# Fp32 expert feed-forward with the core's own tokens stationary and the expert weights moving on two column halves

## The chip, the cores and the metric

The kernel runs on the 8 cores of one Trainium2 chip, one program per core, with no traffic between the cores. Its time is the device time of the slowest core in microseconds (us). Each core has TensorE (PE; its weight loads are shown as PEld), VectorE (DVE), ScalarE (ACT), GpSimd (POOL) and the queue engine SyncE (SP), which here only issues DMAs.

## What is computed

Each of 8 sequences has 56 tokens of width 256. The reference adds a cross-attention over 1500 context keys (16 heads) and then a mixture-of-experts feed-forward block; both work on normalised tokens:

```python
x = x + xattn(layernorm(x), ctx, mask)
h = layernorm(x)
scores = sigmoid(h @ gate_w)                 # 64 experts, the best 6 out of 4 of 8 groups
y = sum over chosen e of w_e * (silu(h @ w_gate[e]) * (h @ w_up[e])) @ w_down[e]   # F = 96
x = x + y + (silu(h @ ws_gate) * (h @ ws_up)) @ ws_down
```

An expert takes at most CAP = 48 tokens in token order over all sequences, so each core needs the choices of all 448 tokens, and for that it computes the attention of all 8 sequences. The feed-forward values it computes only for its own 56 tokens, for all 64 experts, and weighs those that were not chosen with zero.

## The kernel before

**Batches.** The loop on each engine runs over u = 0 to 7, one sequence each, its own first, and in each over three chunks of 125 keys. PE computes the scores of the next chunk (L1242, four row tiles of 32 partitions), then what `side(u, hc)` asks for (hc = 0 to 5, two per chunk), then the weighing of the values of this chunk (`weigh_products`, L1251: eight matmuls of 112 columns, of 64 stationary columns each, so alternately into the lower and the upper 64 PSUM partitions). Among the sides are the projections of the next sequence's keys (L1224) and values (L1233), the output projection of a finished token tile (L1300), and the jobs described next. ACT computes exponentials (`exps`), sums the head of the context (`sum_head`), rounds it (`context_hi`) and empties the banks. DVE clips (`clip`, L912), divides (`save_output`, `attention_output`, L937) and does the layernorms and the routing of each token tile (`token_delta`, `token_moments`, `token_first`, `token_second`, `route`). POOL computes inverse roots (`token_roots`, L449), the low part of the context (`context_lo`) and block-diagonal queries.

**Gate and up.** `gate_up(job)` is cut into 17 jobs. Job 0 is the shared expert; each other job takes one 768 KB piece of weights from `w_raw` (a ring of four) and makes 12 matmuls at L1343, with a 128x128 block of weights stationary and the 56 own tokens (`ownT`) moving. `JOB_STEPS_OF` puts 15 jobs into the loop, at u = 2 (hc 4, 5), u = 3 to 6 (hc 0, 4, 5) and u = 7 (hc 0). The last two pieces (`LATE_JOBS`) come behind the loop. ACT copies each result to `h_gu` (`gate_up_saved`, L624), which is feature-major: features on partitions, tokens along the columns.

**The tail.** Behind the loop DVE finishes the attention of sequence 7 and takes the token tiles 3 and 4 through `token_first`, `token_second` and `route`. ACT applies silu (L733) and POOL multiplies gate by up (`hidden_part`, L531). When the last choice (`pick`) is known, PE counts the places (L1489), DVE makes the weights, DVE and ACT repeat each over 32 features (L1175, L773), PE turns them (L1506) and DVE weighs the hidden values (`weigh_hidden`, L1181).

**Down.** The first two of 16 groups are plain fp32 matmuls (L1520). For the other 14 both operands are split into a high and a low part of fp32r: the weights by `split_hi` on ACT (L744) and `split_lo` on POOL (L536) or DVE (L1198), through a ring of seven, and the hidden values by `hidden_hi` (ACT) and `hidden_lo` (DVE). Their matmuls (L1533) have 112 stationary columns, high and low side by side, and a last one with `both` (L1538) adds the two halves. SP issues all loads in one order written by hand; the loads of the down weights into the ring `w_raw` wait for gate and up jobs by `gu_psum`.

## Time and profile before

| | us |
|---|---|
| median of 3 runs (222.29 to 225.6) | 223.76 |
| the profiled execution | 225.22 |
| its span on the slowest core (core 0) | 223.2 |
| spans of all cores | 217.1 to 223.2 |
| PE / DVE / ACT / POOL busy | 175.6 / 157.0 / 95.0 / 57.3 |
| HBM read | 33.82 MB |

Busy time is the union of an engine's instructions. Every fp32 matmul is shown as two records with a weight load each, so "x24" at L1343 is one job of 12 matmuls; an fp32r matmul is one record. The granted clock of TensorE is either 1.00 (2.4 GHz) or 0.50 (1.2 GHz), and a number between is a mean over a stretch. A chain piece runs up to the start of the next one; a timeline line runs to the end of the last instruction merged in it.

### The profile page before, as it was taken

What the parts mean: (1) busy time and instruction counts of PE and PEld (TensorE: products, weight loads), DVE (VectorE), ACT (ScalarE), POOL (GpSimd) and SP (SyncE); (2) the same over time, 40 slices, a digit from 0 to 9 for tenths busy, and PEclk for the clock granted to TensorE, in tenths of its full rate; (3) what the DMA queues carried; (4) which work ended last, traced back from release to release, by engine and by line L of the source; (5) the groups of instructions that cost most, each with busy time, mean ns of one, the idle gap of its engine ahead of it and who ended that gap; (6) DMA issues with size and microseconds to landing.
All of it is one profiled execution on the core that took longest, in us unless ns stands there. A gap on an engine that the chain in (4) does not pass through costs nothing.

```text
span 223.2 us, 4243 instructions; the slowest of 8 cores (217.1 to 223.2 us)
## 1 busy us (share of the span) xinstructions
PE 175.6 (79%) x1620; PEld 153.7 (69%) x1620; DVE 157.0 (70%) x436; ACT 95.0 (43%) x148; POOL 57.3 (26%) x55
## 2 busy tenths in 40 slices
PE   0477859949849999999999999999613480979983
PEld 0476748837738998999999999999411370865881
DVE  3743753499698499958399467465898989869490
ACT  2327544625424636344724543422540180644630
POOL 4324101090041040041040040100073477512150
PEclk9999695996976999999999999999955555555999
DMA  6894459995350376397376017307693003003000
GB/s 133 163 291 136 115 159 308 341 338 235 106 169 3 106 245 213 105 314 282 101 231 270 32 30 274 128 0 278 207 351 153 3 6 137 1 13 128 3 0 18
DMA packets 11016, 34.20 MB, mean 153 GB/s; under 512 B 1978, under 2 KB 5248, under 8 KB 10992
## 3 DMA queue, kind: packets, MB, share of 16 engines
q1 hardware_dynamic: 10150, 33.70, 45.2%
q10 hardware_dynamic: 842, 0.18, 1.2%
q8 instruction: 14, 0.23, 0.5%
q14 instruction: 10, 0.08, 0.1%
HBM read 33.82 MB, written 0.06 MB: 152 GB/s over the span
## 4 chain that ended last, share of the span: by engine, by line
PE 49%; DVE 19%; POOL 2%; ACT 1%; issue 1%; DVEq 0%; ACTq 0%
PE PS L1343 18%; PE PS L1251 7%; PE PS L1224 6%; PE PS L1233 5%; PE PS L1242 5%; DVE biased L992 3%; PE PS L1520 2%; DVE room_r L1198 2%; DVE xn L834 2%; DVE rden L937 2%; PE PS L1533 1%; PE PS L1300 1%; ACT room_r L744 1%; POOL rstd L449 1%; DVE stats L823 1%
## 5 line engine op out<-in xcount | busy, mean ns | idle before, releaser
L1343 PE MATMUL PS<-ownT,w_raw 128*128 128x56 f32 x384 | 50.0, 293 | 0.0
L1343 PEld LDWEIGHTS PS<-ownT,w_raw 128*128 128x128 f32 x384 | 48.8, 209 | 0.8
L592 ACT ACTIVATE room_p<-PS,sc_bias,sc_scale 125x896 f32<-125x896 f32 (+1 forms) x24 | 26.3, 1097 | 34.1 <-PE PS L1242 34.1
L449 POOL TENSOR_TENSOR rstd<-var_eps,neg_half 112x1 f32<-112x1 f32 (+2 forms) x13 | 8.9, 685 | 99.8 <-DVE var_eps L829 99.8
L1224 PE MATMUL PS<-room_r,room_w 128*128 128x376 f32 x96 | 25.4, 413 | 8.7 <-POOL room_r L464 4.6
L1251 PE MATMUL PS<-room_p,v_sb 125*64 125x112 f32 (+1 forms) x384 | 26.0, 281 | 4.5 <-DVE room_p L912 2.3
L1224 PEld LDWEIGHTS PS<-room_r,room_w 128*128 128x128 f32 x96 | 20.4, 238 | 10.3 <-POOL room_r L464 5.0
L1251 PEld LDWEIGHTS PS<-room_p,v_sb 125*64 125x64 f32 (+1 forms) x384 | 20.5, 147 | 8.6 <-issue 4.2
L1233 PE MATMUL PS<-room_w,room_r 128*125 128x256 f32 (+1 forms) x144 | 23.1, 309 | 0.0
L912 DVE TENSOR_SCALAR room_p<-room_p 125x896 f32<-125x896 f32 (+1 forms) x24 | 20.6, 857 | 3.0 <-ACT room_p L592 2.7
L1242 PE MATMUL PS<-q_bd,k_sb 32*125 32x112 f32 (+1 forms) x384 | 18.9, 316 | 2.9 <-ACT room_p L592 1.4
L1233 PEld LDWEIGHTS PS<-room_w,room_r 128*125 128x125 f32 (+1 forms) x144 | 19.9, 204 | 1.5 <-ACT k_sb L583 0.4
L464 POOL TENSOR_TENSOR room_r<-room_x,room_r 128x752 fp32r<-128x752 f32 x7 | 12.4, 1774 | 28.5 <-ACT room_r L580 28.4
L1242 PEld LDWEIGHTS PS<-q_bd,k_sb 32*125 32x125 f32 (+1 forms) x384 | 14.4, 205 | 7.2 <-issue 3.0
L572 ACT ACTIVATE room_x<-room_x 128x1125 f32<-128x1125 f32 x16 | 18.2, 1139 | 2.2 <-DMA room_x<-in_head 2.2
L624 ACT COPY room_a<-PS 128x336 f32<-128x336 f32 x16 | 7.0, 438 | 22.5 <-PE PS L1343 22.5
L583 ACT ACTIVATE k_sb<-PS,bk_sb 128x376 f32<-128x376 f32 x16 | 9.2, 575 | 13.1 <-PE PS L1224 9.6
L937 DVE SCALAR_TENSOR_TENSOR rden<-room_b 32x112 f32<-32x112 f32 x32 | 11.3, 354 | 0.6
L1300 PE MATMUL PS<-woT,aoT 128*112 128x256 f32 (+1 forms) x20 | 6.2, 439 | 6.9 <-DVE aoT L944 6.9
L880 DVE TENSOR_TENSOR v_sb<-PS,bv_bc 125x512 f32<-125x512 f32 x8 | 5.5, 689 | 7.4 <-PE PS L1233 7.3
L1214 PE MATMUL PS<-ident,xn 112*128 112x112 f32 (+1 forms) x10 | 2.1, 301 | 10.6 <-DVE xn L834 6.4
L1214 PEld LDWEIGHTS PS<-ident,xn 112*128 112x128 f32 (+1 forms) x10 | 1.3, 165 | 11.9 <-DVE xn L834 11.9
(157 smaller groups left out, 268.6 us busy)
## 6 DMA issues: line engine op xcount, KB each, us to landing
w_raw<-in_wgu SPq DMA_DIRECT2D x16, 768.0 KB, 5.3
room_x<-in_head SPq DMA_DIRECT2D x16, 562.5 KB, 5.2
w_raw<-in_wd SPq DMA_DIRECT2D x4, 768.0 KB, 5.0
room_x<-in_tail SPq DMA_DIRECT2D x8, 375.0 KB, 6.7
room_x<-in_wd SPq DMA_DIRECT2D x2, 768.0 KB, 8.2
room_p<-in_wd SPq DMA_DIRECT2D x2, 768.0 KB, 6.0
x_sb<-in_x SPq DMA_DIRECT2D x1, 448.0 KB, 12.2
room_a<-in_wq SPq DMA_DIRECT2D x1, 256.0 KB, 3.0
```

Of the source, the lines that this page charges most:

```text
L449: nc.gpsimd.tensor_tensor(rstd[0:rows, i0:i1], var_eps[0:rows, i0:i1], neg_half[0:rows, i0:i1], ALU.pow).then_inc(rstd_ready, 1)
L464: nc.gpsimd.tensor_tensor(cT_lo[:, v % 2], ctx_tail[:, v % TAILS], cT_hi[:, v % 2].bitcast(F32), ALU.subtract).then_inc(cT_ready, 1)
L572: nc.scalar.activation(ctx_head[:, k % 2], ctx_head[:, k % 2], ACT.Copy, accum_out=head_sum[:, b, k:k + 1]).then_inc(head_summed, 1)
L583: nc.scalar.activation(k_sb[:, buf, j], PS[:, j, 0:KP], ACT.Identity, bias=bk_sb[:, j:j + 1]).then_inc(ready, 1)
L592: return nc.scalar.activation(p[0:rows].rearrange("p r j x -> p r (j x)"), score_banks(rows), ACT.Exp, bias=sc_bias[0:rows, b, chunk:chunk ...
L912: ins = nc.vector.tensor_scalar(p, p, EXP_MIN, EXP_MAX, ALU.max, ALU.min)
L937: ins = nc.vector.scalar_tensor_tensor(out=rden[rows], in0=d, scalar=1e-8, in1=d, op0=ALU.mult, op1=ALU.add)
L1224: ins = mm(PS[:, j, 0:KP], w, c, start=(i == 0), stop=(i == len(terms) - 1))
L1233: ins = mm(dst, x, w, start=(i == 0), stop=(i == len(terms) - 1))
L1242: ins = mm(score_banks(rows)[:, r, j * PR:(j + 1) * PR], k_sb[tile, buf, j, keys], q_bd[tile, buf, j].rearrange("p h s -> p (h s)"), start ...
L1251: ins = mm(PS[GR * q:GR * (q + 1), O_BANK, (y * KH + j) * PR:(y * KH + j + 1) * PR], v[0:rows, j * 2 + q, y:y + 2].rearrange("p y d -> p ( ...
L1343: ins = mm(dst[:, s, u], w[:, u, k, s], ownT[:, k], start=(k == 0), stop=(k == KH - 1))
```

## The change

The feed-forward is turned round. The experts are laid in two sides of 32, side 0 and side 1, each of 8 groups of four. In `gate_up` the 56 own tokens, padded to 64 columns (`ownT`, SR = 64), are stationary and the weights move: per job four matmuls of 384 columns, side 0 into PSUM partitions 0 to 63 and side 1 into 64 to 127. The results are token-major (`gu_sb`). All 16 pieces are in the loop now: u = 7 has jobs at hc 0, 4 and 5. After silu (ACT, four parts of 768 columns) DVE, not POOL, multiplies gate by up (four `hidden_part`s of 128x768, and the shared one of 96x64); PE turns the product in 24 transposes of 128x128 (`turn_hidden`) into banks of 512 columns, and ACT copies them to `hT` (`hidden_turned`, six copies).

The weights of the experts are computed into `w_sb` by two DVE instructions of 56x32, repeated by one DVE and one ACT copy of 128x512 and turned by eight transposes of 128x128. Down is all fp32: 48 matmuls with 64 stationary columns of `hT` and 256 moving columns of weights, side 0 and side 1 in turn, into the two partition halves of one bank. The own tokens and the shared expert are added in PSUM by two further matmuls; ACT copies the upper half out, DVE adds it and SP stores. Every split, `both`, the matmul of it, and the POOL work of the tail other than the inverse roots are gone. The core of the diff:

```diff
-SPLIT_FROM = WD_GROUPS
-RING = 7
-LOW_BY_POOL = (0, 1, 2, 3, 4, 5, 6, 9, 12)
-LOW_BY_VECTOR = (7, 8, 10, 11, 13)
+SIDES, SR = 2, 64
+GROUPS = E // (SIDES * GE)
+SIDE_F = GROUPS * GE * F
+JOBS = 16
+JF = SIDE_F // JOBS
+PART = SIDE_F // FIN
+TURNS = SIDE_F // 512
-JOB_STEPS_OF = {2: (4, 5), 3: (0, 4, 5), 4: (0, 4, 5), 5: (0, 4, 5), 6: (0, 4, 5), 7: (0,)}
+JOB_STEPS_OF = {2: (4, 5), 3: (0, 4, 5), 4: (0, 4, 5), 5: (0, 4, 5), 6: (0, 4, 5), 7: (0, 4, 5)}
...
-            for p in range(2, WD_PIECES):
+            for p in (2, 3, 6, 7, 4, 5):
                 load_down(p)
...
-            split_lo(0)
-            split_lo(1)
             token_roots(NT - 2, False)
-            split_lo(2)
-            split_lo(3)
             token_roots(NT - 1, True)
             token_roots(NT - 1, False)
-            pool.wait_ge(silu_ready, 1)
-            nc.gpsimd.tensor_tensor(sh_gu[:, 0], sh_gu[:, 0], sh_gu[:, 1], ALU.mult).then_inc(hid_ready, 1)
-            for i in range(EARLY_PARTS):
-                hidden_part(i)
...
+            silu_shared()
+            for i in range(FIN):
+                silu_part(i)
+            nc.scalar.activation(warm[:], ident[0:1, 0:1], ACT.Exp)
             tokens_turned(NT - 2)
             exp_logits(NT - 2)
+            hidden_turned(0)
             tokens_turned(NT - 1)
             exp_logits(NT - 1)
+            for i in range(1, TURNS):
+                hidden_turned(i)
+            act.wait_ge(weights_ready, 2)
+            nc.scalar.copy(w_rep[:, HALF_GROUPS:], repeated_weights(1)).then_inc(wrep_late, 1)
+            act.wait_ge(y_psum, 1)
+            nc.scalar.copy(y_other, y_bank[SR:SR + S]).then_inc(y_half, 1)
...
             token_first(NT - 2)
+            dve.wait_ge(silu_ready, 1)
+            nc.vector.tensor_tensor(sh_gu[:, 0], sh_gu[:, 0], sh_gu[:, 1], ALU.mult).then_inc(hid_ready, 1)
+            token_delta(NT - 1)
             token_second(NT - 2)
-            token_delta(NT - 1)
             token_moments(NT - 1)
+            hidden_part(0)
             token_first(NT - 1)
+            hidden_part(1)
+            token_second(NT - 1)
             route(NT - 2, 0)
-            token_second(NT - 1)
+            hidden_part(2)
+            route(NT - 2, 1)
+            hidden_part(3)
+            route(NT - 2, 2)
+            for stage in range(3):
+                route(NT - 1, stage)
...
-                    for s in subs:
-                        for u in range(2):
-                            for k in range(KH):
-                                ins = mm(dst[:, s, u], w[:, u, k, s], ownT[:, k], start=(k == 0), stop=(k == KH - 1))
+                    for k in range(KH):
+                        for side in range(SIDES):
+                            ins = mm(gu_bank(job)[side * SR:(side + 1) * SR], ownT[:, k], w[:, k, side],
+                                     start=(k == 0), stop=(k == KH - 1), skip_group_check=True)
...
+            pe.wait_ge(hT_saved, TURNS)
+            mm(y_bank[0:SR], ident[0:S, 0:SR], x1_own, start=True, stop=False, skip_group_check=True)
+            mm(y_bank[0:SR], sh_gu[:, 0], sd_sb[:], start=False, stop=False, skip_group_check=True)
+            for i in range(2):
+                pe.wait_ge((wrep_ready, wrep_late)[i], 1)
+                for g in range(HALF_GROUPS):
+                    ins = turn(wT_half(i)[:, g], w_rep[:, i * HALF_GROUPS + g].rearrange("p e f -> p (e f)"), ident[:])
                 ins.then_inc(wT_psum, 1)
+            for g in range(GROUPS):
+                pe.wait_ge(h_ready, g // 2 + 1)
...
+                for c in range(SUB):
+                    for side in range(SIDES):
+                        rows = slice(side * SR, (side + 1) * SR)
+                        at = (g * SUB + c) * 128 + side * SR
+                        ins = mm(y_bank[rows], hT[:, at:at + SR], w[:, c, side], start=(side == 1 and g == 0 and c == 0),
+                                 stop=(g == GROUPS - 1 and c == SUB - 1), skip_group_check=True)
```

## Rows read from the trace of the kernel before

**Rows 1.** The page: granted clock in 40 slices of the span.

```profile
PEclk9999695996976999999999999999955555555999
```

**Rows 2.** Stretches: length, PE, PEld, DVE, ACT, POOL busy, clock, DMA share, GB/s.

```profile
60.00:76.00 16.00, 12.28 (x121) 10.45 (x120) 12.28 (x30) 6.97 (x12) 3.53 (x4) 0.79 0.29 93
...
162.95:197.20 34.25, 14.59 (x66) 12.12 (x64) 31.19 (x78) 11.69 (x19) 19.68 (x15) 0.50 0.26 92
197.20:223.20 26.00, 21.25 (x126) 16.86 (x126) 15.51 (x18) 10.68 (x16) 5.98 (x3) 0.81 0.10 35
...
76.60:162.95 86.35, 84.03 (x960) 77.55 (x959) 62.21 (x209) 39.09 (x61) 12.41 (x13) 1.00 0.52 181
```

**Rows 3.** Chain that ended last, in order: start us, us, what (xrecords).

```profile
92.26 5.30 PE PS L1343 x48
97.56 0.92 PE PS L1251 x16
...
99.11 2.82 PE PS L1343 x24
...
123.77 0.86 PE PS L1300 x4
...
167.13 0.27 DVE rden L937
...
197.34 0.43 PE PS L1489 x2
...
199.65 1.88 PE PS L1506 x16
...
202.56 5.01 PE PS L1520 x12
```

**Rows 4.** Timeline, 155 to 200 us: start, us, engine, line; idle before and its releaser.

```profile
161.97 0.99 PE L1251 MATMUL PS<-room_p,v_sb 126*64 126x112 f32 x16 [2.32 <-DVE room_p L912]
...
163.43 3.56 POOL L536 TENSOR_TENSOR room_r<-w_raw,room_r 128x768 fp32r<-128x768 f32 x2
...
164.06 3.90 DVE L937 SCALAR_TENSOR_TENSOR rden<-room_b 32x112 f32<-32x112 f32 x4
...
171.88 3.57 DVE L834 TENSOR_SCALAR xn<-x,mv,rstd 112x256 f32<-112x256 f32 x1 [0.74 <-POOL rstd L449]
...
179.58 0.48 DVE L967 SCALAR_TENSOR_TENSOR x<-room_b,rstd,x_sb 56x256 f32<-56x256 f32 x1 [0.54 <-POOL rstd L449]
...
181.62 6.70 DVE L992 TENSOR_TENSOR biased<-score,rbias_bc 112x64 f32<-112x64 f32 x1
181.76 4.72 POOL L531 TENSOR_TENSOR room_a<-room_a 128x672 f32<-128x672 f32 x3
...
189.04 0.41 DVE L834 TENSOR_SCALAR xn<-x,mv,rstd 56x256 f32<-56x256 f32 x1
...
192.25 0.22 DVE L992 TENSOR_TENSOR biased<-score,rbias_bc 56x64 f32<-56x64 f32 x1
...
193.17 1.09 DVE L997 TENSOR_TENSOR gsc<-top_g 56x8 f32<-56x8 f32 x1
...
194.88 1.15 DVE L999 TENSOR_SCALAR g_pick<-g_left 56x8 f32<-56x8 f32 x1
...
198.31 1.14 ACT L773 COPY room_b<-wtok 56x512 f32<-56x512 f32 x2 [3.71 <-DVE wtok L1172]
```

**Rows 5.** Groups of instructions by line and shape: busy us, mean ns of one, idle before.

```profile
L733 ACT ACTIVATE room_a<-room_a 128x672 f32<-128x672 f32 x4 | 2.8, 752 | 0.0
...
L1198 DVE TENSOR_TENSOR room_r<-room_p,room_r 128x768 fp32r<-128x768 f32 x2 | 1.8, 954 | 2.5 <-ACT room_r L744 2.5
```

**Rows 6.** Timeline, 200 to 224 us, the end of the program.

```profile
218.81 0.37 ACT L782 COPY x_sb<-PS 112x256 f32<-112x256 f32 x1 [4.97 <-PE PS L1533]
...
219.91 0.42 DVE L1201 TENSOR_TENSOR x_sb<-PS,x_sb 56x256 f32<-56x256 f32 x1 [2.71 <-PE PS L1538]
```

**Rows 7.** Waits of the DMA queue: in all us, times, longest us.

```profile
SPq L403 <- PE PS L1343: 41.9, 4, 19.3
```

More of the change, by code:

```diff
@@ L470, in _ @@
                                     pattern=[[-1, 128]], channel_multiplier=1).then_inc(ident_ready, 1)
-            step(nc.gpsimd.memset(both[:], 0.0))
-            for base in (0, -S):
-                step(nc.gpsimd.affine_select(out=both[:], in_=both[:], compare_op=ALU.not_equal, fill=1.0, base=base,
-                                             pattern=[[-1, S]], channel_multiplier=1))
             inverse_roots(TT, 0, 1, 1)
@@ L753, in _ @@
-            split_hi(0)
-            split_hi(1)
-            for n in (2, 3, 4):
-                split_hi(n)
+                part = slice(i * 512, (i + 1) * 512)
+                nc.scalar.copy(hT[:, part], PS[:, i]).then_inc(hT_saved, 1)
+            silu_shared()
+            for i in range(FIN):
+                silu_part(i)
+            nc.scalar.activation(warm[:], ident[0:1, 0:1], ACT.Exp)
             tokens_turned(NT - 2)
             exp_logits(NT - 2)
-            silu_shared()
-            for i in range(EARLY_PARTS):
-                silu_part(i)
@@ L763, in _ @@
-            nc.scalar.activation(warm[:], ident[0:1, 0:1], ACT.Exp)
+            hidden_turned(0)
             tokens_turned(NT - 1)
             exp_logits(NT - 1)
-            gate_up_saved(LATE_JOBS[0])
-            split_hi(5)
-            split_hi(6)
-            nc.scalar.activation(warm[:], ident[0:1, 0:1], ACT.Silu)
-            act.wait_ge(weights_ready, 1)
-            for i in range(FIN // 2, FIN):
-                nc.scalar.copy(w_rep[:, i * PER:(i + 1) * PER], repeated_weights(i)).then_inc(wrep_late, 1)
@@ L1165, in _ @@
-            for t in (NT - 2, NT - 1):
-                for stage in range(t == NT - 2, 3):
-                    route(t, stage)
-            dve.wait_ge(pos_psum, 1)
-            step(nc.vector.tensor_scalar(room_left, pos_bank, CAP - 0.5, None, ALU.is_lt))
-            nc.vector.tensor_tensor(wtok[:], wtok[:], room_left, ALU.mult).then_inc(weights_ready, 1)
-            dve.wait_ge(weights_ready, 1)
-            for i in range(FIN // 2):
-                nc.vector.tensor_copy(w_rep[:, i * PER:(i + 1) * PER], repeated_weights(i)).then_inc(wrep_ready, 1)
@@ L1202, in _ @@
+            for i in range(FIN):
+                weigh_hidden(i)
+            dve.wait_ge(y_half, 1)
+            nc.vector.tensor_tensor(y_sb, y_bank[0:S], y_other, ALU.add).then_inc(y_ready, 1)
             place_general(dve, "dve", general)
@@ L1319, in logits, with gate_up @@
                 ins.then_inc(logit_psum, 1)
-            def gate_up(job, subs=range(SUB)):
+            def gate_up(job):
                 if job_bank(job) == T_BANK:
@@ L1474, in _, with turn_hidden @@
                     branch_to_general(pe, "pe")
+            def turn_hidden(i):
+                pe.wait_ge(hid_ready, ((i + 1) * 512 - 1) // PART + 2)
+                if i == 0:
+                    pe.wait_ge(gu_saved, JOBS + 1)
+                    pe.wait_ge(exp_done, B * TC)
+                for c in range(4):
+                    ins = turn(PS[:, i, c * 128:(c + 1) * 128], gu_sb[:, 0, i * 512 + c * 128:i * 512 + (c + 1) * 128], ident[:])
+                ins.then_inc(hT_psum, 1)
             project_output(NT - 1)
@@ L1479, in _ @@
             logits(NT - 2)
-            gate_up(LATE_JOBS[0])
+            turn_hidden(0)
             turn_tokens(NT - 1)
             logits(NT - 1)
+            for i in range(1, TURNS):
+                turn_hidden(i)
             def places(t):
```

227 lines of the change are left out of this document (67 added, 160 removed).

## The prediction

> **What bounds the kernel now.** I read the page's clock row first, then the busy time by stretches, the chain that ended last, and the timeline of the tail. Three stretches come out.
>
> From 76.60 us, where the first piece of expert weights is worked, to 162.95, where the last weighing of values ends, PE is busy 84.03 of 86.35 us at full clock (97%), DVE 62.21 and ACT 39.09, and the DMA engines are taken to 0.52 [rows 2]. PE sets this stretch, and the chain runs along PE through it [rows 3]. From 162.95 to 197.20, where the last choice is made, DVE is busy 31.19 of 34.25 us and PE 14.59, at half clock [rows 2]: DVE sets it. A good part of that is not work. The same instruction takes 6.70 us beside POOL's products and 0.22 us alone, and another 3.57 and 0.41 [rows 4]. From 197.20 to the end PE is busy 21.25 of 26.00 us, at a mean clock of 0.81 [rows 2]; the clock slices show it at half until shortly before the end [rows 1].
>
> Before 76.6 us the change touches only small fills on POOL and DVE that stand beside the first loads, and I cost it at nothing.
>
> **Gate and up in the loop.** A job is now 24 records in 2.65 us (48 in 5.30) [rows 3], and what sets it is the change of the stationary block 24 times, as only 56 columns move. After the change it is four matmuls of 384 columns. An fp32 matmul of 256 columns costs 0.43 us (0.86 for two) [rows 3], 1.68 ns a column, so four cost 2.58 us one after the other: nothing would be won but for the two halves. Whether halves run side by side the trace shows at L1251, which has the same form (fp32, 64 stationary columns, lower and upper half in turn): eight matmuls of 112 columns would cost 8 x 112 x 1.68 ns = 1.51 us, and take 0.92 [rows 3]. Of that a part is the switch of array shape: a job behind L1242 costs 2.82 us, while one that follows its like costs 2.65 [rows 3], so a switch costs 0.17. The remaining 0.75 us is just four matmuls' time. So pairs overlap in full, and a job costs 2 x 384 x 1.68 ns = 1.29 us. Bounds: 1.29 and 2.58; I take 1.29, since L1251 has the same shape and dtype.
>
> Per sequence of u = 3 to 6 (three jobs) PE saves 3 x (2.65 - 1.29) = 4.08 us and pays one switch more (job at hc 0, then key projection): 3.9 us; four sequences 15.6. The one piece of u = 2 saves 1.4. At u = 7 the timeline has PE idle for 2.32 us before the last weighing, waiting for DVE's clip [rows 4]. The two jobs pulled in from the tail cost 2.6 us and fill that hole, so they cost 0.3; and as DVE sets that hole's end, the 1.4 us saved by the job at hc 0 does not move it. Sum: 15.6 + 1.4 - 0.3 = 16.7 us.
>
> Who is late next? DVE: 62.21 us of work in 86.35 - 16.7 = 69.6 us is 89%, and it works in order, with heavy sequences (two token stages and the query cleaning) beside light ones. ACT has 39.09 us [rows 2], and its bank copies grow only from 336 to 384 columns. The DMA share rises to 0.52 x 86.35 / 69.6 = 0.65, and the ring of four pieces still gives each load about one sequence of lead. I take off 0.3 us for each of the four sequences for waits on DVE or on the split of the context: the loop gains 15.4 us. Bounds: 16.7 without waits; if DVE ran the loop at its own pace with some 10% lost, it would be 11.
>
> A page's rule stands beside the switch: the Trainium skill, TensorEngine Tiling (Array Packing), Key Properties, says that changing the tiling mode drains the engine. The trace agrees, with the 0.17 us between the two costs of a job [rows 3]; without the drain the loop would gain 0.7 us more.
>
> **The DVE stretch behind the loop.** Gone from POOL are the products of hidden values and the low parts of the weights, such as the two in 3.56 us and the three in 4.72 us [rows 4]; POOL keeps only the inverse roots. Of DVE's own lines, L992 then costs 0.22 instead of 6.70, L834 0.41 instead of 3.57, L937 four times 0.27 instead of 3.90, and L997 and L999 (eight columns, an estimate by L992's 0.22 for 64) about 0.2 each instead of 1.09 and 1.15 [rows 3, 4]. That is 6.5 + 3.2 + 2.8 + 0.9 + 0.9 = 14.3 us. Two waits for a root, 0.74 and 0.54 us [rows 4], get other work put in front of them: 1.3 less. Added to DVE: four products of 768 columns, each 0.95 us by the alike subtraction at L1198 (954 ns) [rows 5], 3.8 in all, and the shared one, 0.2. And PE's output projection of the last tile (at half clock) is now waited for, 0.4, as DVE gets there sooner. Two roots now stand beside DVE products, and one must wait for the other: 0.5 each, 1.0. Net: 14.3 + 1.3 - 3.8 - 0.2 - 0.4 - 1.0 = 10.2 us.
>
> A page's rule stands beside this too: the Trainium skill, SBUF — State Buffer, Who interferes with whom, says that a DVE instruction with two SBUF inputs and a POOL instruction that reads SBUF take one port pair exclusively. The trace agrees: L992, ready at 181.62, ends as POOL's run of products ends [rows 4]. By it POOL's roots wait out whole DVE products, which is the 1.0 us already taken from the sum.
>
> What hides the rest: ACT's silu is 752 ns per 672 columns [rows 5], so four parts of 768 take 3.4 us, and run while DVE divides. The 24 transposes of the hidden values I put at 0.2 us each at half clock (one with under half as many columns is 1.88 / 16 = 0.12 [rows 3], and at 0.27 they would grow with the columns): 5 us on PE, in a stretch where DVE is busy for 24. The last eight and ACT's copies come behind the fourth product, with one routing stage of tile 3 and all three of tile 4 still to go on DVE, some 5 us. Without that cover they would cost 2 to 3 us. SP's loads of down weights, which wait 41.9 us for late jobs now [rows 7], go out before the loop's end, and its new order costs nothing.
>
> **From the last choice to the end.** Now 26.00 us [rows 2]. After:
> - last places matmul 0.43 [rows 3] and its signals, 0.6;
> - the two matmuls into `y_bank` (own tokens, shared expert), of 256 columns at half clock: 2 x 0.85 = 1.7, with L1520's 5.01 / 6 = 0.84 each [rows 3] behind them as evidence. DVE's two small instructions and the repeat by ACT, 0.6 us of 512 columns (1.14 for two) [rows 4], are in their shadow;
> - eight transposes at up to 0.2, of which the first four are on the path: 0.9;
> - the first weighing on DVE, 768 columns like L1198's 0.95 [rows 5]: 1.0;
> - down: 48 matmuls in 24 pairs. A pair is 0.43 us at full and 0.85 at half clock. The mean of 0.81 over 26.00 us means full clock for 16.1 of them, so from 207.1 on [rows 2], which agrees with the slices [rows 1]: 4.5 us into the run of L1520, which starts at 202.56 behind the shared expert's matmul of the same width, 1.0 us more [rows 3]. I take the half level for 5.8 us: 6.8 pairs, then 17.2 x 0.43 = 7.4. Together 13.2, with 0.2 to drain;
> - ACT's copy 0.37, DVE's addition 0.42 [rows 6], signals 0.2: 1.0;
> - the store and the end of the program, 223.2 - 220.33 = 2.9 [rows 6].
>
> Sum: 0.6 + 1.7 + 0.9 + 1.0 + 13.4 + 1.0 + 2.9 = 21.5 us, a gain of 4.5. Bounds for down: 10.3 at full clock throughout, 20.4 at half.
>
> **Sum.** 15.4 + 10.2 + 4.5 = 30.1 us off the profiled execution's own 225.22: 195.1. That execution lay 1.46 us above the median of the runs, 223.76, so I forecast 223.76 - 30.1 = 193.7, say 194.
>
> **Rivals.**
> - *Others take over the loop.* DVE at 89% in order, or context halves that ACT and POOL finish too late for the key projection. For it: PE was made to wait for DVE already at u = 7 [rows 4]. Against it: clips have over a chunk of slack. The loop then gains 11 or less: 198 to 202.
> - *The clock stays at half through the down products.* For it: it stayed half through 14.59 us of PE work from 162.95 on [rows 2]. Against: it rose within L1520's run, of just this width. 24 x 0.85 = 20.4 in place of 13.2: 201.
> - *The halves take turns when long streams move* (384 and 256 columns against 112). A job costs 2.58: the loop gains 0.9, loses 0.8 in switches, and the jobs at u = 7 cost 5.2 less the hole, 2.9: a loss of 2.8. Down takes 6.8 matmuls at half clock and 41.2 at 0.43: 23.5, 10.3 more. 223.76 + 2.8 - 10.2 + 5.8 = 222: no difference. Against it stands L1251.
> - *The loop's clock falls* (this one ends slower). From 60 to 76 us PE was busy 12.28 of 16.00 us and had a mean clock of 0.79, so some 6.7 us of it at half [rows 2]. If waits in the loop thin PE out to that share, each us of full-clock work that falls to half costs one more. It decides from 30 us of the loop's 68 on (84.03 - 15.8); with half of them it is 34 lost: 228. Against: PE keeps over 90% here, by the sum above.
> - *Less than forecast on DVE's and PE's path.* If the clock is up when down starts, and waits in the loop are none: 194 - 2.9 - 1.3, 190.
>
> **How the numbers follow.** Forecast 0.63 (188 to 198), others take over the loop 0.15, half clock in down 0.07, halves in turn 0.05, clock falls in the loop 0.04, better than 188 0.06. The range 187 to 202 holds about 0.85 of this. Faster by over 2% (below 219.3) 0.91, within 2% (about what a measurement of this kernel can tell from no change) 0.05, slower by over 2% 0.04.
>
> **What would show it.** A job's eight records at about 1.3 us behind their like, with pairs starting together, and the stretch from the first piece to the last weighing in 71 us (86.35 now): the first step. L992, L834 and L937 at their short durations behind the loop, and about 24 us from the last weighing to the last choice: the second. Some 21.5 us from there, with the clock at half for the first 5 to 6 us of the down run: the third. It would be wrong if a job took 2.6 us, if PE waited over 1 us a sequence for DVE, ACT or the context's low part, or if the hidden values' transposes or copies ended after the last choice.

## The result and the profile after

The changed kernel takes 202.66 us (median of 4 runs, 201.0 to 204.57), beside 224.03 for the kernel before: ratio 0.899, interval [0.890, 0.908]. The ratio and its interval are from runs outside the chip's slower state, of which the changed kernel has four (199.87 to 202.6, median 201.58), while three of the four behind 202.66 were in it. That is faster, but by 21.4 us where I had forecast 30: by the plain median just above the upper end of my range, 202, and by the ratio (0.899 x 224.03 = 201.4) just inside it. The profiled execution took 203.75, with a span of 201.6 on core 7 (195.2 to 201.6 over the cores).

First the three stretches of the sum, each the median of the eight cores: from the first gate/up matmul to the last weighing of values (the start of its last matmul), from there to the last choice, and from there to the end.

| us | before | after | gain | forecast |
|---|---|---|---|---|
| loop | 86.37 | 81.25 | 5.1 | 15.4 |
| DVE stretch | 34.38 | 22.93 | 11.4 | 10.2 |
| last choice to end | 25.75 | 20.50 | 5.3 | 4.5 |
| clock at 1.2 GHz within the loop | 0 | 6.83 | | 0 |

What lies ahead of the loop (73.3 us before, 73.2 after) did not move. Within a kernel it differs by up to 7.4 us from core to core (70.4 to 77.8 in the changed kernel; core 7, the latest, waits 9.0 us for loads of the context there, core 5 hardly), so single executions can differ by some us with no stage changed: where it matters I compare stages. The loop comes out alike in other executions, 81.1 and 81.2 us in e3 and e7 below, which do not touch it. Two of the three terms are in place; the loop is not. It shows in the stretches of core 5, whose loop is like that of the others (columns as in [rows 2]; the last line lies within the first):

```profile
70.38:151.80 81.42, 72.25 (x753) 51.63 (x752) 65.19 (x209) 39.55 (x62) 12.17 (x13) 0.96 0.56 196
...
151.80:174.70 22.90, 9.83 (x50) 7.15 (x48) 20.36 (x82) 10.21 (x18) 2.69 (x4) 0.68 0.48 155
174.70:195.20 20.50, 15.50 (x110) 9.33 (x110) 4.76 (x8) 0.99 (x2) 0.00 (x0) 0.83 0.02 7
...
98.60:102.00 3.40, 3.40 (x18) 3.40 (x18) 1.69 (x7) 1.48 (x3) 0.00 (x0) 0.52 0.17 18
```

PE was busy 84.03 of 86.35 us [rows 2]; now it is busy 72.25 of 81.42 and idle 9.2. The clock, 1.00 throughout before, has a mean of 0.96, and the last line shows where it is lost: behind 98.6 us PE works without a break at 1.2 GHz. The page (core 7) has such places too, as the 6 among the nines in the middle of the clock slices; its second line is the new gate/up group (busy us, mean ns of one record):

```profile
PEclk9999979969669699999996999999799985585899
...
L1260 PE MATMUL PS<-w_raw,ownT 128*64 128x384 f32 x128 | 23.0, 494 | 0.0
```

What does PE wait for? Its waits in the loop of core 5 (us in all, times, longest):

```profile
PE PS L1133 <- DVE xn L751: 5.5, 2, 2.8
PE PS L1170 <- DVE room_b L842: 1.7, 2, 1.5
PE PS L1170 <- DVE room_p L831: 0.9, 2, 0.6
PE PS L1219 <- DVE aoT L863: 0.6, 1, 0.6
PE PS L1143 <- POOL room_r L435: 0.3, 1, 0.3
```

These add up to 9.0 us. In the kernel before, the same list (core 7, the same stretch) has one line, the hole at u = 7 of [rows 4]:

```profile
PE PS L1251 <- DVE room_p L912: 2.3, 1, 2.3
```

The largest is L1133, the transposes of a token tile (`turn_tokens`, at hc 2 of u = 4 and u = 6), which wait 2.8 and 2.7 us for the normalised tokens `xn`. The timeline of the changed kernel, core 5, shows how that comes about:

```profile
88.28 0.94 PE L1170 MATMUL PS<-room_p,v_sb 126*64 126x112 f32 x16
...
89.10 0.72 POOL L420 TENSOR_TENSOR rstd<-var_eps,neg_half 112x1 f32<-112x1 f32 x1 [14.40 <-DVE var_eps L746]
...
89.45 2.60 DVE L831 TENSOR_SCALAR room_p<-room_p 125x896 f32<-125x896 f32 x1
...
89.79 1.51 PE L1260 MATMUL PS<-w_raw,ownT 128*64 128x384 f32 x8
89.79 1.77 POOL L435 TENSOR_TENSOR room_r<-room_x,room_r 128x752 fp32r<-128x752 f32 x1
...
91.97 0.44 DVE L840 SCALAR_TENSOR_TENSOR room_b<-PS,side_sb,o_extra 128x224 f32<-128x224 f32 x1
...
97.96 0.57 DVE L751 TENSOR_SCALAR xn<-x,mv,rstd 112x256 f32<-112x256 f32 x1 [0.74 <-POOL rstd L420]
...
98.58 0.51 PE L1133 MATMUL PS<-ident,xn 112*128 112x112 f32 x2 [2.78 <-DVE xn L751]
98.77 2.90 PE L1152 MATMUL PS<-room_w,room_r 128*125 128x256 f32 x12
```

And the same place in the kernel before, core 7:

```profile
93.47 0.63 DVE L912 TENSOR_SCALAR room_p<-room_p 125x896 f32<-125x896 f32 x1
...
95.34 0.99 PE L1251 MATMUL PS<-room_p,v_sb 126*64 126x112 f32 x16
...
96.38 0.45 DVE L921 SCALAR_TENSOR_TENSOR room_b<-PS,side_sb,o_extra 128x224 f32<-128x224 f32 x1 [2.28 <-PE PS L1251]
...
102.37 0.57 DVE L834 TENSOR_SCALAR xn<-x,mv,rstd 112x256 f32<-112x256 f32 x1 [0.74 <-POOL rstd L449]
...
103.49 0.36 PE L1214 MATMUL PS<-ident,xn 112*128 112x112 f32 x2
```

Both show a race that starts with the last weighing of a sequence. One side is a chain through DVE and POOL: `save_output`, `attention_output`, `token_second`, the inverse root, `xn`. It took 102.94 - 96.38 = 6.6 us and takes 98.53 - 91.97 = 6.6 us. The other side is what PE does up to the transposes: 103.49 - 96.33 = 7.2 us before, 95.80 - 89.22 = 6.6 now (98.58 less the wait); its job at hc 0 is 1.2 us shorter, of which small waits and the projections behind it give 0.6 back. And DVE comes late to the start. Before, its clip was over at 94.10 and it was idle for 2.28 us until the weighing ended. Now the clip begins only at 89.45, 0.23 us behind the end of the weighing where it used to begin 2.86 ahead of it, since PE's two jobs at hc 4 and 5 no longer give DVE their 2.7 us; and it meets POOL's `context_lo` and takes 2.60 us in place of 0.63. So `save_output` begins 2.75 us behind the weighing, not 0.05. The sum of that is the wait: 2.7 for the late start, 0.6 for PE's shorter side, less the 0.5 us by which DVE won before (103.49 - 102.94): 2.8 us. Neither of the two margins, 2.28 and 0.5 us, was to be seen in the list of waits of PE. Behind the wait the value projection, 1.76 us for x12 at 2.4 GHz elsewhere in this loop, takes 2.90.

The other two stretches, on core 7. DVE's from the last weighing to the last choice:

```profile
167.13 0.41 DVE L751 TENSOR_SCALAR xn<-x,mv,rstd 112x256 f32<-112x256 f32 x1
...
168.69 0.96 DVE L1079 TENSOR_TENSOR room_a<-room_a 128x768 f32<-128x768 f32 x1
...
172.25 0.41 DVE L751 TENSOR_SCALAR xn<-x,mv,rstd 56x256 f32<-56x256 f32 x1 [0.52 <-POOL rstd L420]
...
173.38 0.23 DVE L911 TENSOR_TENSOR biased<-score,rbias_bc 112x64 f32<-112x64 f32 x1
```

L911 (was L992) takes 0.23 in place of 6.70 us and L751 (was L834) 0.41 in place of 3.57 [rows 4]; the products cost the forecast 0.96, and only one root is still waited for, 0.52.

The end, as the chain that ended last (start, us, what):

```profile
182.56 0.85 PE PS L1426 x2
183.42 1.04 PE PS L1427 x2
184.46 1.06 PE PS L1431 x4
185.62 0.96 DVE hT L1115
186.63 11.38 PE PS L1444 x96
```

### The profile page after: what moved, and what is told of

Same layout as the page of the kernel before. It is cut to its first block, busy times and chain, and to the rows that moved or that the text cites. A ratio compares the mean times of both kernels' runs of the same rounds, so it can differ in the third digit from the quotient of the medians.

```text
span 201.6 us, 3712 instructions; the slowest of 8 cores (195.2 to 201.6 us)
## 1 busy us (share of the span) xinstructions
PE 151.5 (75%) x1380; PEld 113.4 (56%) x1380; DVE 138.5 (69%) x433; ACT 84.3 (42%) x133; POOL 33.3 (17%) x38
## 4 chain that ended last, share of the span: by engine, by line
DVE 26%; PE 17%; issue 10%; POOL 4%; ACT 2%; DVEq 0%; POOLq 0%
PE PS L1444 6%; PE PS L1152 3%; PE PS L1170 3%; POOL rstd L420 2%; DVE rden L856 2%; POOL room_r L435 2%; DVE rden L858 2%; DVE top_g L913 2%; DVE score L910 1%; DVE biased L911 1%; DVE v_sb L799 1%; PE PS L1260 1%; DVE room_p L831 1%; ACT room_x L513 1%; ACT room_p L533 1%
## 5 line engine op out<-in xcount | busy, mean ns | idle before, releaser
L1143 PE MATMUL PS<-room_r,room_w 128*128 128x376 f32 x96 | 24.1, 396 | 8.6 <-POOL room_r L435 5.5
L1143 PEld LDWEIGHTS PS<-room_r,room_w 128*128 128x128 f32 x96 | 19.0, 222 | 12.5 <-POOL room_r L435 7.8
L1152 PE MATMUL PS<-room_w,room_r 128*125 128x256 f32 (+1 forms) x144 | 25.4, 331 | 0.0
L831 DVE TENSOR_SCALAR room_p<-room_p 125x896 f32<-125x896 f32 (+1 forms) x24 | 22.4, 933 | 2.4 <-ACT room_p L533 2.0
L1260 PE MATMUL PS<-w_raw,ownT 128*64 128x384 f32 x128 | 23.0, 494 | 0.0
L1152 PEld LDWEIGHTS PS<-room_w,room_r 128*125 128x125 f32 (+1 forms) x144 | 21.8, 223 | 1.9 <-issue 1.0
L524 ACT ACTIVATE k_sb<-PS,bk_sb 128x376 f32<-128x376 f32 x16 | 9.2, 574 | 13.4 <-PE PS L1143 12.8
L1260 PEld LDWEIGHTS PS<-w_raw,ownT 128*64 128x64 f32 x128 | 8.2, 136 | 8.7 <-issue 7.5
L794 DVE TENSOR_SCALAR room_x<-head_sum,keep 128x2 f32<-128x2 f32 x8 | 1.8, 226 | 15.1 <-ACT room_x L513 15.0
L1133 PE MATMUL PS<-ident,xn 112*128 112x112 f32 (+1 forms) x10 | 2.2, 314 | 12.1 <-DVE xn L751 12.1
L565 ACT COPY room_a<-PS 128x384 f32<-128x384 f32 x16 | 7.7, 479 | 8.5 <-PE PS L1260 8.0
L1274 PE MATMUL PS<-aoT,room_a 128*128 128x112 f32 (+2 forms) x32 | 6.5, 365 | 3.9 <-ACT aoT L585 3.5
```

What stands on the lines that cost most here:

```text
L524: nc.scalar.activation(k_sb[:, buf, j], PS[:, j, 0:KP], ACT.Identity, bias=bk_sb[:, j:j + 1]).then_inc(ready, 1)
L831: ins = nc.vector.tensor_scalar(p, p, EXP_MIN, EXP_MAX, ALU.max, ALU.min)
L1143: ins = mm(PS[:, j, 0:KP], w, c, start=(i == 0), stop=(i == len(terms) - 1))
L1152: ins = mm(dst, x, w, start=(i == 0), stop=(i == len(terms) - 1))
L1260: ins = mm(gu_bank(job)[side * SR:(side + 1) * SR], ownT[:, k], w[:, k, side], start=(k == 0), stop=(k == KH - 1), skip_group_check=True)
```

## The experiments

Each is the changed kernel with the edit shown. Loop, DVE stretch and end are medians over the cores, defined as in the table. Where a kernel has more lines than the changed one, its line numbers are a few higher.

**e1: the token transposes later.** For the tiles 1 and 2 PE's `turn_tokens` goes from hc 2 to behind `project_values(v, 0)` at hc 3, `logits` to hc 4, and ACT's copies with them.

```diff
+                if t and hc == 3:
+                    turn_tokens(t)
+                if t and hc == 4:
+                    logits(t)
...
-                if t and hc == 2:
-                    turn_tokens(t)
-                if t is not None and hc == 3:
+                if t == 0 and hc == 3:
                     logits(t)
```

> The changed kernel with one thing moved: in the loop, for token tiles 1 and 2, TensorE's transpose of the normalised tokens goes from hc 2 to behind the value projection at hc 3, and the router's product from hc 3 to hc 4, with ScalarE's two steps moved alike. Measured in the changed kernel (medians of the cores): loop, from the first expert piece to the last weighing, 81.25 us, of which 6.83 at half clock; DVE stretch to the last choice 22.93; end 20.50. Theory A (latency of DVE's token stage): at hc 2 of even sequences TensorE waits 2.8 us twice for the normalised tokens, and the idle thins it so far that the clock falls to half twice. With later transposes these waits go and the clock stays up: 2 x 2.8 + 6.83 / 2 = 9.0 us less, loop 72 to 75 us, time near 0.865 of the kernel before. Theory B (DVE as a whole sets the loop, busy 65.2 of 81.4 us and in order): the wait turns up elsewhere, loop 79 to 81 us. Theory C (the loads set it): no change, 81 us.

Measured: 199.04 us (4 runs, 197.72 to 200.51), ratio 0.889 [0.883, 0.896]; loop 75.93, DVE stretch 23.55, end 20.65. One order of instructions is worth 5.3 us of the loop, of which the DVE stretch gives 0.6 back; that is less than theory A had expected (a loop of 72 to 75). The waits for `xn` fall from 5.5 to 2.6 us, and on seven of the eight cores the clock is at 2.4 GHz for the whole loop (core 6, with the same waits, still has 6.8 us at 1.2 GHz). Core 5, its stretch and the place of the wait:

```profile
74.00:149.90 75.90, 69.29 (x753) 48.74 (x752) 65.36 (x209) 39.17 (x62) 12.01 (x13) 1.00 0.60 208
```

```profile
99.29 1.57 PE L1154 MATMUL PS<-room_w,room_r 128*125 128x256 f32 x12
102.22 0.41 PE L1135 MATMUL PS<-ident,xn 112*128 112x112 f32 x2 [1.36 <-DVE xn L753]
```

The same 753 records keep PE busy for 69.29 us in place of 72.25: the half level of the clock cost 3.0 of the 5.3 us, the waits themselves the rest.

**e4: most of the loads made small.** Of the 16 gate/up pieces the last 12 load only 96 of 1536 columns, so they are worked partly on old weights.

```diff
-                sp.dma_start(w_raw[:, r % RAW], wgu_in[r]).then_inc(raw_loaded[r % RAW], 16)
+                part = slice(0, PIECE if r < RAW else 96)
+                sp.dma_start(w_raw[:, r % RAW, part], wgu_in[r][:, part]).then_inc(raw_loaded[r % RAW], 16)
```

> The changed kernel, but of each gate and up piece from the fifth on only 96 of 1536 columns are loaded, so TensorE works in part on older weights: 12 x 720 KB of loads are left out. Theory A and B (VectorE's latency or its work sets the loop): loop 81.25 us as before, within 0.5. Theory C (loads set it, since in the changed kernel the pieces take 7.9 us to land instead of 5.3): loop under 78 us.

Measured: 203.47 us (one run); loop 81.08, DVE stretch 22.92, end 20.21. On core 1 the DMA share in the loop falls from 0.55 to 0.30, and the loop takes 81.41 us in place of 81.37, so these loads are no part of the miss:

```profile
72.92:154.33 81.41, 72.21 (x753) 51.65 (x752) 65.19 (x209) 39.53 (x62) 12.20 (x13) 0.96 0.30 93
```

**e5 and e6: the context's high half earlier.** ACT's `context_hi(v + 1)` goes from hc 5 to hc 4, ahead of `gate_up_saved`, to get POOL's `context_lo` out of the clip's way; e6 does that on top of e1.

```diff
-                if hc == 5 and v + 1 < B:
-                    context_hi(v + 1)
...
+                if hc == 4 and v + 1 < B:
+                    context_hi(v + 1)
                 if (u, hc) in JOBS_AT:
                     gate_up_saved(JOBS_AT[u, hc])
```

> ACT writes the high half of the next sequence's context at hc 4, ahead of its copy of the gate/up bank, and no longer at hc 5; POOL's low half follows it, so it ends earlier beside DVE's clips, and the key projection finds it done. Theory A (part of the loop's lost time is the collision of POOL's low half with the clip and the wait of the key projection for it, together some 2 to 4 us): the loop falls from 81.2 to 77.5 to 79.5 us, and the waits of L1143 for POOL are gone. Rival B (only the early token transposes cost, and the rest hides behind them): the loop stays within 0.5 us of 81.2. Rival C: the gate/up copy comes later by 0.9 us and its bank is late for the next job: the loop grows by up to 1 us.

> The token transposes of tiles 1 and 2 later (as in e1, loop 75.9 us, 199.0 us in all) and the context's high half earlier (as in e5). Theory A (the two causes are separate and add up): loop 72 to 74 us, about 196 us in all, ratio to before near 0.875. Rival B (they are one and the same wait): loop 75.5 to 76, ratio 0.889 as in e1. The clock stays at 2.4 GHz in the whole loop in both.

Measured: e5 205.25 us (3 runs), loop 81.95; e6 197.79 us (4 runs, 197.28 to 199.76), ratio 0.885 [0.876, 0.893], loop 76.30. In the loop the move loses 0.7 and 0.4 us. That is the size of e5's rival C, but not its cause: on core 5 PE waits 2.4 us in place of 1.7 for `save_output`, and not for a gate/up bank. The 76.30 of e6 lies outside both of its theories. That e6 reads 1.3 us below e1 is not in its loop, and the intervals overlap. The timeline of e5, core 5, shows why nothing was won:

```profile
88.99 0.82 ACT L521 CAST room_r<-room_x 128x752 fp32r<-128x752 f32 x1 [0.93 <-issue]
...
90.06 0.72 POOL L420 TENSOR_TENSOR rstd<-var_eps,neg_half 112x1 f32<-112x1 f32 x1 [14.39 <-DVE var_eps L746]
90.40 2.61 DVE L831 TENSOR_SCALAR room_p<-room_p 125x896 f32<-125x896 f32 x1
90.75 1.78 POOL L435 TENSOR_TENSOR room_r<-room_x,room_r 128x752 fp32r<-128x752 f32 x1
```

ACT's rounding begins 17.65 us into the loop in both kernels (88.99 - 71.34 here, 88.03 - 70.38 in the changed kernel): ACT waits there for a column of the context that DVE writes (L794), so at this place the edit brought it forward by nothing. Nor would that have helped: POOL has `context_lo` behind an inverse root in its own order, and that root waits 14.4 us for DVE's variance. It is DVE that lets POOL go, just ahead of its own next clip. The edit thus left the collision of clip and `context_lo` as it was, and context and root were not changed round on POOL; e9 below gives the collision's size.

**e10: the transposes later still,** at the start of hc 4, their logits behind `project_values(v, 1)`, together with the unread matmuls of e7 (below).

```diff
+                t = finished_tile(u - 2)
+                if t and hc == 4:
+                    turn_tokens(t)
                 if hc == 4 and v < B:
                     project_values(v, 1)
+                if t and hc == 4:
+                    logits(t)
...
-                if t and hc == 2:
-                    turn_tokens(t)
-                if t is not None and hc == 3:
+                if t == 0 and hc == 3:
                     logits(t)
```

> The token transposes of tiles 1 and 2 later still: at the start of hc 4, their logits behind project_values(v, 1) of the same half chunk; and the three unread matmuls of e7 before the last places matmul. Theory A (what is left of the wait for xn, 2 x 1.3 us in e1 and e6, goes as well, and the warm clock of e7 adds up): loop 73 to 74.5 us, end 18.1, about 193.5 to 195.5 us in all, ratio near 0.868. Rival B (the wait goes to the logits, for ACT's copy, or DVE's route waits and the DVE chain sets the loop anyway): loop 75.5 to 77. The clock stays at 2.4 GHz in the loop and in down.

Measured: 199.07 us (4 runs, 198.57 to 200.73), ratio 0.888 [0.880, 0.896]; loop 78.78, end 17.39. Both theories missed: A gave 73 to 74.5 us, B 75.5 to 77. The wait for `xn` is gone from core 5's list, but it is not saved: the weighing of values waits for a clip that stands in DVE's order behind `xn`, so a wait of 1.8 to 1.9 us stands there twice:

```profile
105.72 0.99 PE L1171 MATMUL PS<-room_p,v_sb 125*64 125x112 f32 x16 [1.90 <-DVE room_p L832]
```

With stalls of 1.9 us the half level is back on some cores (3.4 us of it in the median), and the loop ends 2.9 us above e1's. So it is not one badly placed instruction alone: other instructions in DVE's order are late too.

**e11 and e13: less work on DVE.** Each clip covers two of four row tiles (half of the values stay unclipped); e13 does that on top of e1.

```diff
-                p = p_sb[0:chunk_rows(n % TC), n % 3]
+                p = p_sb[0:chunk_rows(n % TC), n % 3, 0:ROW_TILES // 2]
                 ins = nc.vector.tensor_scalar(p, p, EXP_MIN, EXP_MAX, ALU.max, ALU.min)
```

> The changed kernel with each of DVE's clips in the loop over half of the columns (two of four row tiles; the rest is left unclipped): some 15 clips of 0.63 to 2.6 us become about half as long, 6 to 8 us less work on DVE. Nothing on PE, ACT, POOL or the queues changes. Theory A (PE's idle time in the loop is DVE being late in its order, for itself and for the roots): the loop falls from 81.2 to 74 to 78 us, and the half level of the clock in it from 6.8 us to 0 to 3.4. Rival B (it is late for other reasons: loads, the ring of pieces, the context): 80.5 to 81.5.

> The token transposes as in e1 and the clips over half of the columns as in e11 (half of the values are left unclipped), nothing else. In e1 PE still waits 6.6 us of 75.9 in the loop, all for DVE or POOL, and is busy for 69.3. Theory A (that rest is DVE's load in order too): the loop falls to 71 to 73.5 us and PE's waits there to under 4 us. Rival B (the rest is the latency from one engine to the next, whatever DVE's load): 74.5 to 76. The clock stays at 2.4 GHz in the loop; the stretch behind the loop stays at 23.5 and the end at 20.5.

Measured: e11 202.08 us (one run), loop 77.96 in the median (76.5 to 81.9 over the cores, with 0 to 13.7 us of half clock); e13 193.48 us (one run), loop 73.87 on every core within 0.05, no half clock. The clips gave less than I had expected: DVE's busy time in core 5's loop falls by 3.3 us (65.19 to 61.88), not by 6 to 8. The loop falls by 3.3 (clock included) and, from e1 to e13, where both are at 2.4 GHz, by 2.1, with nothing changed but DVE's load. In e13 PE still waits 4.5 us, where I had put the bound at 4, and the loop is 0.4 above my upper bound. Its two largest waits in the loop, core 5, and its stretch:

```profile
PE PS L1135 <- DVE xn L753: 2.3, 2, 1.2
PE PS L1172 <- DVE room_b L844: 1.3, 1, 1.3
```

```profile
72.19:146.23 74.04, 69.23 (x753) 48.76 (x752) 62.09 (x209) 39.32 (x62) 12.40 (x13) 1.00 0.63 212
```

**e9: both sides on one column half,** from the fourth job and from the second group of down on. The sums of the two sides then run together, so its values are not the reference's.

```diff
-                            ins = mm(gu_bank(job)[side * SR:(side + 1) * SR], ownT[:, k], w[:, k, side],
-                                     start=(k == 0), stop=(k == KH - 1), skip_group_check=True)
+                            half = side if job <= 3 else 0
+                            ins = mm(gu_bank(job)[half * SR:(half + 1) * SR], ownT[:, k], w[:, k, side],
+                                     start=(k == 0 and (side == 0 or job <= 3)), stop=(k == KH - 1), skip_group_check=True)
...
-                        rows = slice(side * SR, (side + 1) * SR)
+                        half = side if g == 0 else 0
+                        rows = slice(half * SR, (half + 1) * SR)
```

> From the fourth job on, and in down from the second group on, the matmuls of both sides write the lower 64 partitions of their bank (the sides are thereby added up, so gate/up values and the result are not the reference's): same matmuls, same columns, same loads, but all on one column half of the array. Theory A (the price of 1.29 us a job and 0.43 us a pair comes from the two column halves running side by side): a job 2.58 us, the loop 90 to 94 us (some 13 jobs by 1.29 us more, less the idle time that they fill), down 19.5 to 24 us in place of 10.9. Rival B (the price comes from long streams alone, whatever half they use): loop 81, down 11.

Measured: 217.73 us (one run); loop 87.45, end 28.79, down 20.02 in place of 10.89. The timeline of core 5 has a clip, one job, two jobs in a row, and a quarter of down:

```profile
91.14 2.60 DVE L831 TENSOR_SCALAR room_p<-room_p 125x896 f32<-125x896 f32 x1
...
92.78 2.79 PE L1261 MATMUL PS<-w_raw,ownT 128*64 128x384 f32 x8
...
104.87 5.05 PE L1261 MATMUL PS<-w_raw,ownT 128*64 128x384 f32 x15
109.75 0.49 PE L1261 MATMUL PS<-w_raw,ownT 128*64 128x384 f32 x1
...
197.46 5.34 PE L1446 MATMUL PS<-room_p,hT 128*64 128x256 f32 x24
```

Two jobs run from 104.87 to 110.24, 5.37 us, so the second costs 5.37 - 2.79 = 2.58. In the changed kernel two cost 2.80 and one 1.51, so the second costs 1.29, and the quarter of down 2.76. The column halves are worth a factor of two in a job (2.58 to 1.29), as I had read it from L1251. The loop grows by 6.2 us, less than the 13 x 1.29 = 16.8 of added work, because DVE is in time again and nothing of the loop is at 1.2 GHz: PE is busy 84.86 of 87.40 us and the wait for `xn` is 0.7.

```profile
72.10:159.50 87.40, 84.86 (x753) 55.85 (x752) 64.29 (x209) 39.35 (x62) 12.71 (x13) 1.00 0.56 190
```

That is the kernel before in small, and the third witness for the cause: make PE slower and its waits go.

The clip line shows the collision with `context_lo` nearly by itself. The clip starts 1.08 us ahead of the end of the weighing (92.22), and `save_output` still begins 1.45 us behind it, at 93.67. With its 0.63 us the clip would have been in time, so the 0.7 us of wait left here go with the collision. By the same arithmetic, an estimate, it makes 1.9 of the 2.8 us in the changed kernel: there the clip would have ended at 90.08, and `save_output` began at 91.97.

**e2: the two halves one after the other.** The loop over `side` goes outside the loop over `k` and over `c`.

```diff
-                    for k in range(KH):
-                        for side in range(SIDES):
+                    for side in range(SIDES):
+                        for k in range(KH):
...
-                for c in range(SUB):
-                    for side in range(SIDES):
+                for side in range(SIDES):
+                    for c in range(SUB):
```

> The changed kernel with the side as the outer index in gate_up (side, then k) and in the down products (side, then c), so that two matmuls in a row go to the same partition half. If the overlap of the two halves is what makes a job 1.29 us, a job takes near 2.5 us, and the down products, 10.9 us from first to last start in the changed kernel, near 20 us. The loop has some 9 us of TensorE idle time to take 16 x 1.2 = 19 us of it, so 81.25 becomes about 90. If the array overlapped them anyway, or the time of a job were that of its moving reads, nothing changes.

Measured: 201.3 us (one run); loop 81.19, end 20.64, down 11.26. I had expected that to undo the overlap, with a loop of about 90 us and down near 20, and it didn't. More on it in the last section.

**e3: the products on POOL as before.** The five products gate x up go behind POOL's last root.

```diff
+            pool.wait_ge(silu_ready, 1)
+            nc.gpsimd.tensor_tensor(sh_gu[:, 0], sh_gu[:, 0], sh_gu[:, 1], ALU.mult).then_inc(hid_ready, 1)
+            for i in range(FIN):
+                pool.wait_ge(silu_ready, i + 2)
+                part = gu_sb[:, :, i * PART:(i + 1) * PART]
+                nc.gpsimd.tensor_tensor(part[:, 0], part[:, 0], part[:, 1], ALU.mult).then_inc(hid_ready, 1)
...
-            hidden_part(0)
```

> The changed kernel with the five products gate by up (four of 128x768, one of 96x64) back on GpSimd, behind its last inverse root, instead of on VectorE. VectorE has 4.0 us less to do. Theory: GpSimd's run of some 7.3 us holds up the first VectorE instruction with two SBUF inputs that comes beside it, as in the kernel before, so the DVE stretch goes from 22.93 us to 25 to 26. Rival: the two engines work side by side, and the stretch gets shorter, 19 to 20 us.

Measured: DVE stretch 27.16 (22.93 in the changed kernel), end 18.70 (20.50); the time is 206.25 us, 2 runs. DVE's own work is 4 us less and its stretch 4.2 us longer. The end is 1.8 us shorter: 20 of the 24 transposes of hidden values now come late, from 177.35 on, and the last places matmul behind them takes 0.29 us, as in e7 below. Core 5:

```profile
168.46 7.36 DVE L757 TENSOR_SCALAR xn<-x,mv,rstd 56x256 f32<-56x256 f32 x1 [0.73 <-POOL rstd L420]
168.61 7.07 POOL L502 TENSOR_TENSOR room_a<-room_a 128x768 f32<-128x768 f32 x4
```

An instruction of 0.41 us lasts until POOL's run of products is over. The Trainium skill, SBUF — State Buffer, Who interferes with whom, says that the shared ports are an exclusive lock and that the engine which comes second is blocked, not slowed down. The trace agrees: DVE ends at 175.82, 0.14 us behind POOL's 175.68. That was the second term of the forecast, and e3 shows it for the products: what taking them off POOL won behind the loop is that DVE has the ports for itself. The low parts of the weights, which stood beside L834 and at the end of L992 before, were not put back by themselves.

**e7: work for PE ahead of the last choice.** Three fp32 matmuls of 256 columns, which nobody reads, ahead of the last places matmul.

```diff
+            pe.wait_ge(hT_saved, TURNS)
+            for i in range(3):
+                mm(PS[:, 5, 0:256], ident[:], hT[:, i * 256:(i + 1) * 256], start=True, stop=True, skip_group_check=True)
             places(NT - 1).then_inc(pos_psum, 1)
```

> Three fp32 matmuls of 256 columns whose result nobody reads, into a bank already emptied, ahead of the last matmul of places, so that PE works while DVE makes the last choice. Theory A (the end of the program pays for the clock being at 1.2 GHz for its first 5 to 7 us, and work ahead of it raises the clock earlier): the half level ends 1.5 to 2.5 us earlier and the stretch from the last choice to the end falls from 20.5 to 19.0 to 19.7 us. Rival B (the three do not bring the rise forward): 20.4 to 20.6. Rival C (they are still running when the last choice comes): 20.6 to 21.5.

Measured: 197.46 us (one run); loop 81.24, DVE stretch 22.92, both as they were; end 18.09 in place of 20.50. It gains 2.4 us, more than the 0.8 to 1.5 I had expected: the chain of small steps up to the first down matmul falls from 4.63 to 3.16 us, and down from 10.89 to 10.20, at 2.4 GHz from its first pair on every core. Core 7:

```profile
172.97 1.56 PE L1424 MATMUL PS<-hT,ident 128*128 128x256 f32 x6
175.90 0.29 PE L1418 MATMUL PS<-pick,before 56*56 56x64 f32 x2 [1.37 <-DVE pick L924]
...
178.91 2.81 PE L1447 MATMUL PS<-w_raw,hT 128*64 128x256 f32 x24 [0.68 <-DVE hT L1115]
```

The places matmul, 0.43 us in both kernels [rows 3], takes 0.29.

**e12: e1 and e7 together.** The edits are those two.

> The token transposes as in e1 (loop 75.9 us, 199.0 us in all) and the three unread matmuls of e7 (end 18.1 in place of 20.5 us). Theory A (loop and end are separate stretches, so the gains add up): about 196.3 us, ratio near 0.877, and 1 to 2.5 us above e10. Rival B (the loop's gain is given back behind it): 198 to 200.

Measured: 196.32 us (4 runs, 195.25 to 197.35), ratio 0.874 [0.866, 0.883]; loop 75.92, DVE stretch 23.55, end 17.94, no half clock in the loop or in down. Both gains hold side by side. It is the best version here that leaves nothing out, 6.3 us below the changed kernel by the medians and 5.6 by the two ratios, 0.899 and 0.874.

## Why the prediction was right and wrong

**The price of a job came out.** The second of two jobs costs 1.29 us, as worked out; one alone costs 1.51, so the switch is 0.22 where I had 0.17. e9 shows that the halves carry the factor of two.

**The step that failed** is "I take off 0.3 us for each of the four sequences for waits on DVE or on the split of the context: the loop gains 15.4 us". The gain was 5.1 (16.7 less four times 0.3 is 15.5, so the term was also 0.1 off as a sum). On core 5, whose loop took 81.42 us in place of 86.35 - 15.4 = 70.95, the 10.5 us divide like this. PE's work at full clock is 69.29 (from e1, the same records) where my terms make it 84.03 - 15.6 - 1.4 - 1.4 + 2.6 = 68.2: 1.1 us. The clock adds 72.25 - 69.29 = 3.0. Idle time is 9.2 where my sum left 70.95 - 68.2 = 2.75: 6.4 us. The 1.2 us taken off for waits is thus the term that was mis-sized; the prediction's own sign of being wrong, over 1 us of waiting a sequence, is what came, with 9.0 us in under six sequences. Most of that idle time is DVE's: e1 and e13 take 7.4 us off the loop, clock included, by one order and by less DVE work, while loads (e4) take off nothing. Of e13's 73.87 us, 2.9 lie above my 70.95; 1.1 are work, and the remaining waits, for `xn` and `save_output` again, were not taken apart further.

I had the right rival, others take over the loop, with 198 to 202 us and a chance of 0.15. I set it low on two grounds. "Clips have over a chunk of slack" was true of the clips, which cost 0.9 us, but no answer for the longer chain to `xn`. And a DVE at 89% looked as if 11% were spare, where what counts is the margin of the tightest race. The margins were in the trace of the kernel before. DVE had 2.28 us to spare ahead of `save_output`, and PE would lose 2.7 in the two jobs before it: 0.4 late. Its chain then took 6.6 us against PE's 7.2, which would lose another 1.2 to 1.4: 1.0 to 1.3 us of wait, twice in the loop, without the collision of the clip with `context_lo`, and 2.0 more with it. My lower bound for the loop's gain, 11 us "with some 10% lost", does not come out of its own numbers either: a gain of 11 is a loop of 75.35 us, in which DVE's 62.21 are 83%, and it came to 80% (65.19 of 81.42).

**The clock's part** I had as a rival of its own, "if waits in the loop thin PE out", from 30 us on. It came, smaller: behind two waits of 2.8 us 6.8 us went at 1.2 GHz, which cost 3.0. How much it is differs from core to core with the waits alike: in e11 stalls of 2.6 and 2.5 us brought none of it on two cores and 13.7 us on another. The forecast's ground against it, that PE keeps over 90%, also fails: 72.25 of 81.42 is 89%.

**The DVE stretch** came out at 11.4 us of gain for 10.2. The durations of L911, L751, and the products are those forecast. My reading of L992 was a little off: POOL's three products end at 186.48 [rows 4], and L992 ends at 188.32, as does the low part behind them (188.25), so its end goes with that one. Two costs were put too high: one root is waited for, 0.52 us, in place of two at 0.5 each, and the output projection isn't waited for (0.4).

**The end** gained 5.3 for 4.5. On core 7 the two matmuls into `y_bank` took 1.9 us (forecast 1.7), the first transposes 1.06 (0.9), the weighing 0.96 (1.0). The mis-sized term is down, 11.4 us with its drain for 13.4: the clock rose about 1.6 us into the run, not 5.8. I read that as the work of the y and transpose matmuls ahead of it: I had carried over the place in the old run of L1520 and not what PE did before. e7 bears this out: with three more matmuls ahead the clock is up from the start and down takes 10.20, my lower bound of 10.3.

**Luck.** The loop missed by 10.3 us. That the whole missed by 8.7 only is no merit of the forecast: the other two stretches gave 2.0 us more than their sums, from terms that were too high.

## What to carry to other kernels

When one engine's work in an in-order loop is cut, look for the tightest race at each point where it meets another engine: take the time of both sides from the trace of before, and subtract. A busy share, 89% here by the forecast, says nothing of it, and a list of waits shows only the races that are already lost. A lost race can cost twice, by the wait and by the clock that may fall with it, so move the waiting instruction behind work that is ready (5.3 us here), but not past the point at which something else is due (e10), and give PE something to do ahead of a serial tail (2.4 us).

## What the runs showed of the hardware that I had not expected

The two column halves overlap although their matmuls are issued one group after the other. In e2 a whole group of three matmuls goes to the lower half before the upper half gets its first one, and yet the loop loses nothing (81.19 us for 81.25) and down 0.4 us (11.26 for 10.89); at down's start on core 5 the records come singly for 0.9 us, and in pairs from there on. The timeline of down in e2, core 5, shows one half ahead of the other at the border of two weight pieces:

```profile
183.47 0.38 PE L1444 MATMUL PS<-room_x,hT 128*64 128x256 f32 x1
183.53 0.38 PE L1444 MATMUL PS<-w_raw,hT 128*64 128x256 f32 x1
```

A matmul on `room_x`, the next piece, starts 0.06 us ahead of one on `w_raw`, the piece before it, though the latter is issued first. So the overlap needs both halves in use, not a fine alternation. How far apart the two may be issued was not tried beyond one group. And a stall of DVE behind POOL is a matter of whole runs of instructions: in e3 one tensor_scalar lasted until four products of POOL, 7.07 us together, were over.
